# State-space scan with five of its eight products with C taken through transposes and ScalarE, and residual seams that also use GpSimd

## The diff under test

- A piece is now both channel chunks of two states. The slots, decays and scans stay 1024 columns wide, eight pieces a sequence.
- In pieces 1, 3 and 5 VectorE multiplies by C as before, and TensorE sums by matmuls with the identity. In the other five the scan writes over its slot in SBUF; TensorE transposes each state (four 128x128 blocks) into PSUM bank 7, ScalarE copies it out (two copies of 128x256) scaled by C as a value per partition, and TensorE transposes it back, accumulating into the sum in bank 6. GpSimd multiplies nothing by C any more.
- C with time on the partitions is made once, at the start of the loop, by 64 matmuls into bank 7. Rows of C are loaded for three pieces only.
- Bank 7 serves the transposed states and the output projection in turn.
- In the seams the loops are unrolled. GpSimd normalizes groups 3 and 7, adds groups 2 and 6, and in the first seam makes a quarter of Y; VectorE adds group g before it takes the statistics of group g-1.

```diff
-BCN = 4
+BCN = NST
...
+            POOL_NORMS = [g for g in range(NG) if g % 4 == 3]
+            POOL_ADDS = [g for g in range(NG) if g % 4 == 2]
...
+            def add(e, g):
+                e.wait_ge(normed[g], GROUP)
+                e.tensor_tensor(group(X, g), group(X, g), group(Z, g), ALU.add).then_inc(added[g], 1)
...
-                    with e.Fori(0, NT // GROUP) as i:
-                        e.wait_ge(normed, i * GROUP + GROUP)
-                        k = bass.ds(i * GROUP, GROUP)
-                        e.tensor_tensor(X[:, k, :], X[:, k, :], Z[:, k, :], ALU.add).then_inc(added, 1)
-                        if not final:
-                            wait_alone(e, added, i + 1)
-                            for t in range(GROUP):
-                                k = bass.ds(i * GROUP + t, 1)
-                                e.bn_stats(flat(STAT[:, k, :]), flat(X[:, k, :])).then_inc(stat_done, 1)
+                    for g in range(NG + 1):
+                        if g < NG and g not in POOL_ADDS:
+                            add(e, g)
+                        if g and not final:
+                            e.wait_ge(added[g - 1], 1)
+                            for k in range((g - 1) * GROUP, g * GROUP):
+                                e.bn_stats(STAT[:, k, :], one(X, k)).then_inc(stat_done, 1)
...
-                            for t in range(1, GROUP):
-                                k = bass.ds(i * GROUP + t, 1)
-                                e.tensor_scalar(flat(Y[:, k, :]), flat(X[:, k, :]), RSTD[:, k], NMR[:, k], ALU.mult, ALU.add).then_inc(y_made, 1)
+                        for k in range(NT):
+                            if k % 8 in (0, 2, 4, 6):
+                                e.tensor_scalar(one(Y, k), one(X, k), RSTD[:, k:k + 1], NMR[:, k:k + 1], ALU.mult, ALU.add).then_inc(y_made, 1)
...
+                    for g in range(NG):
+                        if g not in POOL_NORMS:
+                            for k in range(g * GROUP, (g + 1) * GROUP):
+                                e.activation(one(Z, k), one(Z, k), ACT.Identity, scale=RSTD[:, k:k + 1], bias=NMR[:, k:k + 1]).then_inc(normed[g], 1)
...
+                            if k % 8 in (1, 5):
...
+                @block.gpsimd
+                def _(e):
+                    e.wait_ge(norm.nmr, 1)
+                    for g in range(NG):
+                        if g in POOL_NORMS:
+                            for k in range(g * GROUP, (g + 1) * GROUP):
+                                e.tensor_scalar(one(Z, k), one(Z, k), RSTD[:, k:k + 1], NMR[:, k:k + 1], ALU.mult, ALU.add).then_inc(normed[g], 1)
+                    for g in POOL_ADDS:
+                        add(e, g)
+                    if into_y:
+                        e.wait_ge(norm.nmr, 2)
+                        for k in range(NT):
+                            if k % 8 in (3, 7):
+                                e.tensor_scalar(one(Y, k), one(X, k), RSTD[:, k:k + 1], NMR[:, k:k + 1], ALU.mult, ALU.add).then_inc(y_made, 1)
...
-                NQ, NH = BCN, 4
-                NPC, NSH = CH * NST // NQ, NST // NQ
-                POOLED = (3, 7)
...
+                PN = 2
+                NPC, NH, NW = NST // PN, 4, 4
+                VECTOR = (1, 3, 5)
+                TURNED = [k for k in range(NPC) if k not in VECTOR]
+                PAIR = [([*VECTOR] + TURNED).index(k) for k in range(NPC)]
+                NV, NA = len(VECTOR), PN * len(TURNED)
+                DA_BANK, H_BANK, ABANK, TBANK = 0, 4, 6, 7
+                BB = tb("m_b_rows", [P, NPC, PN, SEQ])
+                CB = tb("m_c_rows", [P, NV, PN, SEQ])
+                CT = tb("m_c_turned", [P, BATCH * TPB * NST])
+                WT = tb("m_weighed", [P, NW, TPB, DIN])
...
-                HB = Y[:, :, :].rearrange("p t d -> p (t d)").rearrange("p (k n s) -> p k n s", n=NQ, s=SEQ)
-                names2 = ("a_ready zeroed abs exp ln dt_ready du_ready da_ready dbx_ready h_ready "
-                          "hc_vector hc_pool hc_used skip_ready g_ready o_psum z_ready stat").split()
+                HB = Y[:, :, :].rearrange("p t d -> p (t d)").rearrange("p (k n c s) -> p k n c s", n=PN, c=CH, s=SEQ)
...
+                def slot(m, k, s):
+                    return (m * NA + turned(k, s)) % NW
...
+                def left(i, k):
+                    i, k = i + k // NPC, k % NPC
+                    if k in VECTOR:
+                        return R["hc_used"], i * NV + VECTOR.index(k) + 1
+                    return R["t_psum"], i * NA + turned(k, PN - 1) + 1
...
+                            for k in range(NPC):
+                                past(e, R["dbx_ready"], (i - 1) * NPC + k + 1)
+                                at = PAIR[k] * PN * SEQ
+                                e.dma_start(BB[:, k, :, :].rearrange("p n s -> p (n s)"), bc_rows[i:i + 1, at:at + PN * SEQ].to_broadcast([P, PN * SEQ]))\
+                                 .then_inc(b_in[k], 16)
+                                if k in VECTOR:
+                                    v = VECTOR.index(k)
+                                    past(e, R["hc_vector"], (i - 1) * NV + v + 1)
+                                    e.dma_start(CB[:, v, :, :].rearrange("p n s -> p (n s)"),
...
+                            past(e, *left(i, k - NH))
+                            e.tensor_tensor(HB[:, k % NH, :, :, :], BB[:, k, :, :].unsqueeze(2).to_broadcast([P, PN, CH, SEQ]),
+                                            DU[:, m, :, :].unsqueeze(1).to_broadcast([P, PN, CH, SEQ]), ALU.mult).then_inc(R["dbx_ready"], 1)
...
-                            if (k - 1) % NPC in POOLED:
-                                piece(-1, outputs)
                             piece(2, inputs)
-                            if k == 3:
+                            if k == 2:
...
+                        def decays(s):
+                            def of(i, m, k):
+                                if s == 0:
+                                    if k == 0:
+                                        wait_alone(e, R["dt_ready"], i + 1)
+                                    past(e, R["h_ready"], i * NPC + k - 1, alone=True)
+                                n = PAIR[k] * PN + s
+                                for ch in range(CH):
+                                    at = (s * CH + ch) * SEQ
+                                    e.activation(decay(k)[:, at + 1:at + SEQ], DT[:, ch, bass.ds(i, 1), 1:SEQ].rearrange("p a s -> p (a s)"), ACT.Exp,
+                                                 scale=A[:, ch, n:n + 1]).then_inc(R["da_ready"], 1)
+                            return of
+                        def weigh(s):
+                            def of(i, m, k):
+                                if isinstance(i, int) and i * NA + turned(k, s) == 0:
+                                    e.wait_ge(R["ct_psum"], 1)
+                                    e.activation(CT[:, :], ps[:, TBANK, :], ACT.Copy).then_inc(R["ct_ready"], 1)
+                                    e.wait_ge(R["ct_ready"], 1)
+                                past(e, R["wt_used"], i * NA + turned(k, s) - NW + 1)
+                                wait_alone(e, R["t_psum"], i * NA + turned(k, s) + 1)
+                                for t in range(TPB):
+                                    c = bass.ds(i * (TPB * NST) + t * NST + PAIR[k] * PN + s, 1)
+                                    e.activation(WT[:, slot(m, k, s), t, :], ps[:, TBANK, t * DIN:(t + 1) * DIN], ACT.Copy, scale=CT[:, c])\
+                                     .then_inc(R["wt_ready"], 1)
...
                         def step(k, piece, sequence):
-                            piece(1, decays)
-                            if k == 1:
+                            for s in range(PN):
+                                piece(1, decays(s))
+                                piece(-1, weigh(s), TURNED)
+                            if k == 4:
+                                sequence(1, z_copy)
+                            if k == 2:
                                 sequence(-2, softplus)
...
-                            hb = HB[:, k % NH, :, :].rearrange("p n s -> p (n s)")
-                            h = hb if k in POOLED else ps[:, H_BANK:H_BANK + 2, :].rearrange("p a n -> p (a n)")
+                            hb = HB[:, k % NH, :, :, :].rearrange("p n c s -> p (n c s)")
+                            h = ps[:, H_BANK:H_BANK + 2, :].rearrange("p a n -> p (a n)") if k in VECTOR else hb
...
+                            v = VECTOR.index(k)
+                            e.wait_ge(c_in[v], (i + 1) * 16)
                             e.wait_ge(R["h_ready"], i * NPC + k + 1)
-                            e.tensor_tensor(HB[:, k % NH, :, :].rearrange("p n s -> p (n s)"),
-                                            ps[:, H_BANK:H_BANK + 2, :].rearrange("p a n -> p (a n)"),
```

(116 more changed lines are left out.)

52 lines of the change are left out of this document (11 added, 41 removed).

## What the kernel has to compute

```python
def step(h, inp):
    dt_t, B_t, C_t, x_t = inp
    dA = jnp.exp(A * dt_t[..., None])
    h = h * dA + (x_t * dt_t)[..., None] * B_t[:, None, :]
    y = jnp.einsum('bdn,bn->bd', h, C_t)
    return (h, y)
_, ys = jax.lax.scan(step, h0, xs)          # over 256 time steps
y = ys.swapaxes(0, 1) + xb * D
return (y * silu(z)) @ W_out
```

## Where the time went without the edit

| | us |
|---|---|
| time, median of 3 runs (lowest to highest) | 2080.17 (2080.12 to 2081.09) |
| the profiled execution: its own time / its span | 2076.37 / 2074.4 |
| whole span, busy: PE / DVE / ACT / POOL | 1605.9 / 1648.2 / 1359.6 / 1202.1 |
| 100 us of the second loop (1600 to 1700), busy: PE / DVE / ACT / POOL | 65.79 / 98.90 / 54.88 / 90.38 |
| granted TensorE clock in those 100 us | 0.90 of full |
| first scan starts / last store of Z of the second loop starts | 1486.63 / 1949.42 |

### One profiled run, no edit

The page is one execution under the profiler, slowest core; times in us unless marked ns, Lnnn a source line. Parts: engine busy times, 40 slices in busy tenths (PEclk is TensorE's granted clock), DMA queues, the critical chain, the costliest instruction groups (busy, mean ns, idle before and its releaser), DMA issues. The chain is left out here.

```text
span 2074.4 us, 43770 instructions
## 1 busy us (share of the span) xinstructions
PE 1605.9 (77%) x11660; PEld 1199.4 (58%) x11660; DVE 1648.2 (79%) x4404; ACT 1359.6 (66%) x4252; POOL 1202.1 (58%) x1684
## 2 busy tenths in 40 slices
PE   3888888881799999896999998949666665666475
PEld 2666666660466666683666666836454554554365
DVE  4887777784899999555899996557699999999644
ACT  2897888894577778544777776448755555554445
POOL 1665666661577777424677765400389999999300
PEclk9999999995899999997999999979889999899688
DMA  5100000000000000000000000000243344333001
GB/s 158 25 2 2 2 1 2 1 1 1 1 1 0 0 0 0 1 1 1 2 0 0 0 0 1 1 0 6 109 159 142 142 148 150 147 144 142 18 12 41
DMA packets 28880, 81.22 MB, mean 39 GB/s; under 512 B 6868, under 2 KB 19136, under 8 KB 20416
## 3 DMA queue, kind: packets, MB, share of 16 engines
q1 hardware_dynamic: 28736, 79.70, 10.9%
HBM read 77.07 MB, written 2.62 MB: 38 GB/s over the span
## 5 line engine op out<-in xcount | busy, mean ns | idle before, releaser
L1582 PE MATMUL ps<-Y,ident 128*128 128x256 f32 x1024 | 287.0, 438 | 169.5 <-POOL Y L1466 97.7
L761 POOL TENSOR_SCALAR w_probs<-w_probs,w_sum 128x192 f32<-128x192 f32 (+1 forms) x512 | 250.5, 508 | 189.8 <-DVE w_sum L895 188.6
L1582 PEld LDWEIGHTS ps<-Y,ident 128*128 128x128 f32 x1024 | 217.5, 220 | 235.3 <-POOL Y L1466 110.5
L1508 ACT ACTIVATE ps<-m_dt,m_A 128x255 f32 (+1 forms) x512 | 213.3, 462 | 203.4 <-DVE ps L1539 135.7
L443 POOL TENSOR_SCALAR a_probs<-a_probs,a_sum 128x256 f32<-128x256 f32 x512 | 242.0, 491 | 168.5 <-DVE a_sum L545 168.5
L1460 POOL TENSOR_TENSOR Y<-m_bcb,m_du 128x1024 f32<-128x1024 f32 x128 | 301.5, 2371 | 27.9 <-PE ps L1582 27.2
L812 ACT ACTIVATE w_probs<-w_scores,w_min 128x192 f32<-128x192 f32 (+1 forms) x512 | 212.1, 417 | 106.3 <-DVE w_min L889 105.4
L484 ACT ACTIVATE a_probs<-a_scores,a_min 128x256 f32<-128x256 f32 x512 | 253.5, 500 | 18.2 <-DVE a_min L539 18.1
L539 DVE CUSTOM_DVE_ANT_0 a_scores<-ps,a_dist 128x256 f32<-128x256 f32 x512 | 186.5, 420 | 58.0 <-PE ps L623 31.8
L751 POOL TENSOR_TENSOR w_rs<-w_qk,w_xpos 128x256 f32<-128x256 f32 x256 | 207.1, 838 | 33.0 <-DVE w_qk L865 29.9
L1539 DVE TENSOR_TENSOR_SCAN ps<-ps,Y 128x1024 f32<-128x1024 f32 x96 | 219.7, 2289 | 3.1
(11 more groups left out here) (192 smaller groups left out, 3809.5 us busy)
## 6 DMA issues: line engine op xcount, KB each, us to landing
m_bcb<-m_bc_rows SPq DMA_DIRECT2D x64, 1024.0 KB, 4.7
X<-in_x SPq DMA_DIRECT2D x4, 512.0 KB, 6.7
out_x<-X SPq DMA_DIRECT2D x8, 256.0 KB, 2.3
w_qkv<-in_wqkv SPq DMA_DIRECT2D x2, 768.0 KB, 4.5
a_copies_in<-in_copies SPq DMA_DIRECT2D x1, 1024.0 KB, 7.0
g_w<-in_w SPq DMA_DIRECT2D x2, 341.0 KB
a_rope<-in_rope SPq DMA_DIRECT2D x1, 512.0 KB, 3.8
w_wo<-in_wo SPq DMA_DIRECT2D x2, 256.0 KB, 4.8
```

Of the source, the lines that this page charges most:

```text
L761: e.tensor_scalar(pr, pr, SM[:, m, s, j:j + 1], 1.0, ALU.mult, ALU.mult).then_inc(S["n_ready"], 1)
L1508: e.activation(decay(k)[:, n * SEQ + 1:(n + 1) * SEQ], DT[:, ch, bass.ds(i, 1), 1:SEQ].rearrange("p a s -> p (a s)"), ACT.Exp, scale=A[:, ...
L1582: ins = e.matmul(ps[:, ABANK + m, ch * SEQ:(ch + 1) * SEQ], ident[:, :], HB[:, k % NH, n, :], start=(k == 0 and n == 0), stop=(k == NPC - ...
```

## Forecast, written ahead of the run

VectorE was taken to bound the second loop and the seams before; after the change VectorE and ScalarE are nearly even in the loop. 2080 - 29 (loop) + 7 (start) - 18 (seams) = 2040 us, range 2005 to 2076 us.

## Measured

Faster: a run takes 3.0% less time than it did.

The changed kernel takes 2018.05 us (median of 4 runs, 2014.84 to 2018.92) against 2080.14 us: ratio 0.9704, 95% interval 0.9685 to 0.9722, or 62 us less. The forecast was 2040 us, from 2005 to 2076 us. The profiled execution has a span of 2016.7 us, 57.7 us under that of before.

What follows compares the result with a forecast made beforehand.

Steps and rivals of the forecast that it cites:

- The forecast for the loop: State-space scan loop: 29 us gained over 16 sequences, against 7 us added at its start.
- The period of a sequence: Scan loop: a sequence falls from 28.5 to 26.7 us, a gain of 1.8 us.
- VectorE's 24.8 us of work: Scan loop: VectorE's floor a sequence after losing three of six products, 3.7 us.
- nearly even: Scan loop: ScalarE's 23.6 us a sequence stands close to VectorE's 24.8 us, the two coupled piece by piece.
- such a run of three (pieces 6, 7 and 0): Scan loop: after these neighbouring turned (transposed) pieces ScalarE needs 3.3 us a piece where a scan gives 2.3.
- The start: Start of scan loop: 128 matmul instructions making C take 20 us; ScalarE waits after two pieces, +7 us.
- The seams: Between stages: 5 us less in each of three seams, 1 or 2 in the last, 2 for Y: -18 us.
- The way to slower: Scan loop: transposes, copies and exponentials in series through bank 7, about 31 us a sequence, 2105 us; slower 0.10.

## Review

### Why the prediction was right, and where its terms were off

**The direction and the range were right**: 2040 us forecast with 2005 to 2076, 2018 measured against 2080. The size was not: 62 us came off where 40 were forecast. The main cause of the outcome is two gains of like size. In the scan loop a sequence takes 25.69 instead of 28.40 us, as VectorE no longer multiplies three of six pieces by C; the loop as a whole gave 31.0 us net of a slow start, which took back 13.6. The forecast for the loop was 29 less 7, so both of its terms were too small, and their errors partly cancel. In the seams VectorE's gaps are gone, and GpSimd takes a share of the work: 27.9 us. With only the seams changed, and the scan loop of before, the kernel took 2044.93 us beside 2078.41 for the kernel before on that chip, with its scan loop at 474.8 us as before.

**The period of a sequence (forecast 26.7 us, measured 25.69): a term was off and the binding engine was misnamed.** The prediction took VectorE's 24.8 us of work plus 1.9 us of stalls. VectorE's work is 23.3 us (90.65% of 25.69), mostly since its max-and-add of dt fell from 2010 to 677 ns; its stalls are 2.4 us. But they are not what sets the pace: ScalarE's queue does. It is busy 22.8 us a sequence and waits 2.6 us for the transposes that feed its copies, which leaves 0.2. The prediction saw that the two engines are "nearly even" and summed ScalarE's work well (23.6 us), but left out those waits. Two runs show it. With a fourth product left on VectorE, which is 1.22 us more work for VectorE and two states less for ScalarE to copy, the period fell to 24.85 us and the scan loop by 12.8 us (2006.68 us in all); had VectorE set the pace, it would have risen. With VectorE's three products placed so that no three pieces that go through the transposes follow one another, the period stayed at 25.71 us and VectorE's stalls at 2.2, where the prediction laid most of its stalls to such a run of three (pieces 6, 7 and 0). Neither run parts ScalarE's work from its waits, as the fourth product takes away copies and transposes alike.

**The max-and-add of dt (put at its old length, measured 1.33 us shorter).** This VectorE instruction, one a sequence, reads two inputs from SBUF and writes SBUF. The prediction left it in VectorE's 24.8 us unchanged. Before, it met a GpSimd instruction in progress. The timelines of before, VectorE and GpSimd:

```profile
1674.96 1.92 DVE L1530 SCALAR_TENSOR_TENSOR m_dt<-m_dt,m_softplus 128x512 f32 x1
```
```profile
1673.98 2.35 POOL L1460 TENSOR_TENSOR Y<-m_bcb,m_du 128x1024 f32<-128x1024 f32 x1
1676.82 2.35 POOL L1460 TENSOR_TENSOR Y<-m_bcb,m_du 128x1024 f32<-128x1024 f32 x1 [0.49 <-PE ps L1582]
```

GpSimd ends at 1676.33, VectorE 0.55 us later, as in 15 of the 16 sequences. After, GpSimd has ended at 1655.41 and stands still until 1657.12 when it comes (in every second sequence it starts 0.14 to 0.15 us before GpSimd's end, and takes 0.68 to 0.70 us):

```profile
1655.45 0.66 DVE L1583 SCALAR_TENSOR_TENSOR m_dt<-m_dt,m_softplus 128x512 f32 x1
```
```profile
1653.05 2.36 POOL L1500 TENSOR_TENSOR Y<-m_b_rows,m_du 128x1024 f32<-128x1024 f32 x1 [0.67 <-PE ps L1646]
1657.12 2.37 POOL L1500 TENSOR_TENSOR Y<-m_b_rows,m_du 128x1024 f32<-128x1024 f32 x1 [1.71 <-PE ps L1666]
```

With this instruction moved to a place beside GpSimd in the changed kernel, it took 1516 ns in the mean, and again ended half a microsecond after GpSimd's instruction. The Trainium skill, page "SBUF — State Buffer", section "Who interferes with whom", states as a rule that a VectorE instruction with two SBUF inputs contends with a GpSimd instruction that reads SBUF, through a port pair that they share and that it calls an exclusive lock. The three timelines agree. Moving it made the loop 6.1 us slower and the period 0.68 us longer for 0.84 us of added length, so the 1.33 us a sequence that it gained were probably part of the gain; nobody had planned for them, and to that extent the gain was luck. How large a part they are stays open, as its slack differs from place to place.

**The start (forecast +7 us, measured 13.6).** The prediction put 128 instructions at 0.16 us each, 20 us. They took 27.46 us, 0.215 each, with the clock at its lower level of 1.2 GHz throughout (0.50 of 2.4 GHz; it had fallen 2 us before the first of them). The windows before and during them (length; busy us of PE, PEld, DVE, ACT and POOL; granted clock, DMA share, GB/s):

```profile
1440.00:1460.00 20.00, 17.54 (x70) 11.40 (x70) 11.22 (x30) 14.65 (x41) 0.00 (x0) 0.96 0.05 11
1456.00:1458.50 2.50, 1.49 (x7) 0.98 (x6) 0.00 (x0) 1.19 (x3) 0.00 (x0) 0.99 0.05 13
1458.50:1460.50 2.00, 0.83 (x3) 0.11 (x1) 0.00 (x0) 0.84 (x2) 0.00 (x0) 0.50 0.00 0
1461.00:1474.00 13.00, 13.00 (x62) 13.00 (x63) 7.48 (x4) 9.10 (x19) 8.79 (x5) 0.50 0.89 246
1474.00:1488.00 14.00, 14.00 (x66) 13.95 (x66) 1.31 (x2) 0.00 (x0) 2.39 (x2) 0.50 0.23 73
```

The eight loads that the price of 0.16 us came from stood in a stretch at a mean clock of 0.83 (1947 to 1949 us). Loads of the same shape for the loop's transposes, at 0.97, recur every 0.113 us (35.6 / 316), which is in keeping with the clock as the reason; no run timed the 128 instructions at the higher level:

```profile
L1646 PEld LDWEIGHTS ps<-ident,Y 128*128 128x128 f32 x316 | 35.6, 145 | 53.8 <-issue 23.8 <-ACT m_weighed L1558 22.3 <-DVE Y L1592 6.4
```

That C makes ScalarE wait after two pieces was right. With the 64 matmuls replaced by four transposes of C's rows, VectorE's wait of 16.27 us before its third scan was 0.84 us and the scan loop 13.6 us shorter (2004.01 us in all).

**The seams (forecast -18 us, measured -27.9): right mechanism, undersized.** The forecast was 5 us in each of three, 1 or 2 in the last and 2 for Y; the stages gave 7.9, 6.1, 8.0, 1.6 and 4.3. The term that was off is VectorE's part, put at 13 us for six adds and 32 statistics. From its first add to its last statistics it took 11.3 us (1906.37 to 1917.68), as a group of four statistics takes 0.86 us unrolled, not 1.10. GpSimd's share is the smaller one: without GpSimd in the seams the first three took 16.5 us instead of 14.9, and 21.0 to 22.9 before. How much of the rest is the unrolling and how much the new order was not parted.

**The way to slower, 31 us a sequence by a chain through bank 7, did not come.** (By its own terms 31 us a sequence make about 2109 us, not 2105.) The waits before ScalarE's copies are 2.6 us a sequence in all. The second state of each of the five pieces waits 0.16 us: two exponentials stand between any two pairs of copies and cover most of the transposes. The largest wait is elsewhere, about 1.0 us a sequence before one copy alone, that of piece 4's first state. Its transposes stand in TensorE's queue behind the output projection, which waits for bank 7, and behind the sums of piece 3. TensorE's rows, then ScalarE's:

```profile
1654.16 1.15 PE L1676 MATMUL ps<-m_wout,m_gt 128*128 128x128 f32 x8 [1.19 <-ACT m_weighed L1558]
1655.15 1.89 PE L1666 MATMUL ps<-Y,ident 128*128 128x256 f32 x8
1656.88 0.60 PE L1646 MATMUL ps<-ident,Y 128*128 128x128 f32 x4
```
```profile
1657.69 0.84 ACT L1558 ACTIVATE m_weighed<-ps,m_c_turned 128x256 f32<-128x256 f32 x2 [1.02 <-PE ps L1646]
```

So the order on TensorE, not the chain through bank 7 alone, makes over a third of the waits. No run changed that order, and what it would give is open.

### What to carry to other kernels

When work is moved from the busiest engine to one with room, add the waits that the work brings along to the receiver's busy time, and recount which engine binds: here moving one product less (four left on VectorE, not three) made the scan loop 12.8 us shorter. What is made once ahead of a loop has a price that the loop's average hides; look at what the first iteration waits for. A loop of short instructions can hide gaps (here VectorE's 2.38 us a group of add and statistics became 1.54), which unrolling and a later wait together took away without giving any work to another engine.

### What the runs showed of the hardware

- 128 matmul instructions of 16 columns, each with a load of 128x128 weights, kept TensorE busy for all of 27.4 us at a granted clock of 0.50. The clock had fallen 2 us before them, after a stretch at 0.96 in which TensorE was busy 17.54 of 20 us, and the higher one was back 8 us after them (1.00 from 1496 us on). The Trainium skill, page "TensorE: Matmul & The Clock Gate", section "Part 1: The HAM clock gate", says that activity releases the throttle; in this stretch a TensorE that was always busy by the profile did not get the higher clock.
- In the scan loop the granted clock is 0.97 with TensorE busy 71 to 72% of the time, and was 0.90 with 66%.
- A VectorE scan of 1024 columns takes 2283 ns from PSUM and SBUF into SBUF and 2286 ns into PSUM, beside GpSimd or not (no scan of the two kernels took under 2261 or over 2299 ns); its product with C, from PSUM, stays at 1222 ns, as it was with 1225. Of the large VectorE instructions of the loop only the one with two inputs in SBUF changed its length.
- In the seams the same shows on VectorE's adds, which also read two inputs from SBUF: in the third seam the two that ran beside GpSimd's normalizations took 0.97 and 0.96 us, the other four 0.67 to 0.69, and without GpSimd in the seams all eight took 0.69.
